# A Mamba scan kernel on eight cores: softplus's clamp moved to GpSimd, its series summed in a PSUM bank of the decay ring

## The diff under test

`sp_exp` is |v|'s exponential, `sp_small` the clamped one. The clamp becomes a GpSimd instruction at GpSimd's turn 10. The square is written to a bank of the decay ring, which now counts 17 turns a period (16 decays and one turn for the sums, behind turn 11); ScalarE issues the square in its turn 8. The three sums on VectorE move from behind turn 9 to behind turn 11, and each of them now reads or writes that bank.

```diff
-DT_AT, SOFTPLUS_EXP_AT, SOFTPLUS_CLAMP_AT, SOFTPLUS_LOG_AT, SOFTPLUS_SUM_AT, DT_X_AT = 5, 5, 7, 7, 9, 14
+DT_AT, SOFTPLUS_EXP_AT, SOFTPLUS_CLAMP_AT, SOFTPLUS_LOG_AT, DT_X_AT = 5, 5, 10, 7, 14
+SUM_AFTER = 11
+RING = NS + 1
+def ring_at(m, n):
+    return m * RING + n + (n > SUM_AFTER)
+def sum_at(m):
+    return m * RING + SUM_AFTER + 1
...
                 nc.scalar.activation(u[:, d % 2, :], u[:, d % 2, :], ACT.Ln, bias=past_split[:, 0:1]).then_inc(s_ssq, 1)
+            def softplus_square(i, d):
+                m = i * ND + d
                 act.wait_ge(s_scl, m + 1)
-                nc.scalar.activation(sp_exp[:], sp_small[:], ACT.Square, scale=SERIES_SCALE,
+                bank_free(sum_at(m - 1))
+                nc.scalar.activation(p_da[sum_at(m - 1) % RD][:], sp_small[:], ACT.Square, scale=SERIES_SCALE,
                                      bias=series_mid[:, 0:1]).then_inc(s_ssq, 1)
...
+            def bank_free(at):
+                at -= RD
+                m, n = at // RING, at % RING
+                if n == SUM_AFTER + 1 and m == NCH * ND - 1:
+                    bank_free(at)
+                elif n == SUM_AFTER + 1:
+                    act.wait_ge(s_dt, m + 2)
+                elif at >= 0 and n - (n > SUM_AFTER) in BY_DVE:
+                    act.wait_ge(s_stv, m * NDV + BY_DVE.index(n - (n > SUM_AFTER)) + 1 + C_STV)
+                elif at >= 0:
+                    act.wait_ge(s_scan, m * NS + n - (n > SUM_AFTER) + 1 + C_SCAN)
...
-                        if n < NS - RD:
-                            decay(i, d, n + RD)
-                        elif after[0] < NCH:
-                            decay(*after, n + RD - NS)
+                        m = i * ND + d
+                        refill(m, n + (n > SUM_AFTER) + RD)
+                        if n == SUM_AFTER:
+                            refill(m, SUM_AFTER + 1 + RD)
...
             def softplus_sum(i, d):
                 m = i * ND + d
+                p_sum = p_da[sum_at(m - 1) % RD][:]
                 dve.wait_ge(s_ssq, 2 * m + 3)
-                nc.vector.scalar_tensor_tensor(out=sp_small[:], in0=sp_exp[:], scalar=SERIES_REST, in1=sp_small[:],
+                nc.vector.scalar_tensor_tensor(out=p_sum, in0=p_sum, scalar=SERIES_REST, in1=sp_small[:],
                                                op0=ALU.add, op1=ALU.mult).then_inc(s_ssm, 1)
                 dve.wait_ge(s_ssm, 2 * m + 1)
-                nc.vector.scalar_tensor_tensor(out=sp_small[:], in0=u[:, d % 2, :], scalar=log_split[:, 0:1], in1=sp_small[:],
+                nc.vector.scalar_tensor_tensor(out=p_sum, in0=u[:, d % 2, :], scalar=log_split[:, 0:1], in1=p_sum,
                                                op0=ALU.subtract, op1=ALU.add).then_inc(s_ssm, 1)
                 dve.wait_ge(s_ssm, 2 * m + 2)
                 dve.wait_ge(s_dtr, m + 1)
-                nc.vector.tensor_tensor(dt[:, d % 2, :], dt[:, d % 2, :], sp_small[:], ALU.add).then_inc(s_dt, 1)
+                nc.vector.tensor_tensor(dt[:, d % 2, :], dt[:, d % 2, :], p_sum, ALU.add).then_inc(s_dt, 1)
...
-                        if n == SOFTPLUS_CLAMP_AT and after[0] < NCH:
-                            softplus_clamp(*after)
-                        if n == SOFTPLUS_SUM_AT and after[0] < NCH:
+                        if n == SUM_AFTER and after[0] < NCH:
                             softplus_sum(*after)
...
+            def softplus_clamp(i, d):
+                m = i * ND + d
+                pool.wait_ge(s_sex, 3 * m + 2)
+                pool.wait_ge(s_dt, m)
+                nc.gpsimd.tensor_scalar(sp_small[:], sp_exp[:], LOG_SPLIT, None, ALU.min).then_inc(s_scl, 1)
...
+                        if n == SOFTPLUS_CLAMP_AT and (d < ND - 1 or i + 1 < NCH):
+                            softplus_clamp(*((i, d + 1) if d < ND - 1 else (i + 1, 0)))
```

More of the change, by code:

```diff
@@ L643, in copy_y, with refill @@
                 nc.scalar.activation(yt_s[:], p_yt[(d + 1) % 2][:], ACT.Copy).then_inc(s_yts, 1)
+            def bank_free(at):
[9 more added lines that the diff above has]
+                    act.wait_ge(s_scan, m * NS + n - (n > SUM_AFTER) + 1 + C_SCAN)
             def decay(i, d, n):
-                m, before = i * ND + d, (n - RD) % NS
+                m = i * ND + d
                 if n == 0:
                     act.wait_ge(s_dt, m + 1)
[L650 to L654, removed]
-                    .then_inc(s_exp, 1)
+                bank_free(ring_at(m, n))
+                nc.scalar.activation(p_da[ring_at(m, n) % RD][:], dt[:, d % 2, :], ACT.Exp, scale=neg_a[:, d, n:n + 1])\
+                    .then_inc(s_exp, 1)
+            def refill(m, at):
+                if at == SUM_AFTER + 1:
+                    if m + 1 < NCH * ND:
+                        softplus_square((m + 1) // ND, (m + 1) % ND)
+                    return
+                m, at = m + at // RING, at % RING
+                if at == SUM_AFTER + 1:
+                    refill(m, at)
+                elif m < NCH * ND:
+                    decay(m // ND, m % ND, at - (at > SUM_AFTER))
             def pack_heads():
@@ L671, in keep_state @@
                 act.wait_ge(s_hcv, m * NDV + k + 1 + C_HCV)
-                nc.scalar.activation(state_v[:, d, k:k + 1], p_da[n % RD][:, CH - 1:CH], ACT.Copy).then_inc(s_stv, 1)
+                nc.scalar.activation(state_v[:, d, k:k + 1], p_da[ring_at(m, n) % RD][:, CH - 1:CH], ACT.Copy)\
+                    .then_inc(s_stv, 1)
             def keep_state_h(i, d, n):
@@ L732, in _ @@
             softplus_log(0, 0)
+            softplus_square(0, 0)
             for n in range(RD):
@@ L870, in softplus_sum @@
                 dve.wait_ge(s_dtr, m + 1)
-                nc.vector.tensor_tensor(dt[:, d % 2, :], dt[:, d % 2, :], sp_small[:], ALU.add).then_inc(s_dt, 1)
+                nc.vector.tensor_tensor(dt[:, d % 2, :], dt[:, d % 2, :], p_sum, ALU.add).then_inc(s_dt, 1)
             def scan(i, d, n):
                 m, e = i * ND + d, (i * ND + d) * NS + n
-                psum = p_da[n % RD][:]
+                psum = p_da[ring_at(m, n) % RD][:]
                 dve.wait_ge(s_exp, e + 1 + NS)
@@ L902, in times_c @@
                     dve.wait_ge(s_cl[n // 4], i * 16 + 16)
-                nc.vector.tensor_tensor(hc_v[:, (m * NDV + k) % RV, :], cc[:, BY_C.index(n), :], p_da[n % RD][:], ALU.mult)\
-                    .then_inc(s_hcv, 1)
+                nc.vector.tensor_tensor(hc_v[:, (m * NDV + k) % RV, :], cc[:, BY_C.index(n), :],
+                                        p_da[ring_at(m, n) % RD][:], ALU.mult).then_inc(s_hcv, 1)
             def input_stats(c):
@@ L963, in _ @@
                 first_convolution(t)
-            softplus_clamp(0, 0)
             softplus_sum(0, 0)
@@ L1051, in times_c @@
                     .then_inc(s_hcg, 1)
+            def softplus_clamp(i, d):
+                m = i * ND + d
+                pool.wait_ge(s_sex, 3 * m + 2)
+                pool.wait_ge(s_dt, m)
+                nc.gpsimd.tensor_scalar(sp_small[:], sp_exp[:], LOG_SPLIT, None, ALU.min).then_inc(s_scl, 1)
+            softplus_clamp(0, 0)
             dt_x(0, 0)
```

## What the kernel has to compute

```python
dt = jax.nn.softplus(jnp.einsum('blr,dr->bld', dt, dt_w) + dt_b)
A = -jnp.exp(A_log)
def step(h, inp):
    dt_t, B_t, C_t, x_t = inp
    dA = jnp.exp(dt_t[:, :, None] * A[None])
    dBx = (dt_t * x_t)[:, :, None] * B_t[:, None, :]
    h = dA * h + dBx
    y_t = jnp.einsum('bdn,bn->bd', h, C_t)
    return (h, y_t)
```

## Baseline

| | before |
|---|---|
| time, median of 3 runs | 1895.58 us (1891.53 to 1896.12) |
| span of the profiled execution | 1901.2 us (slowest core; all cores 1879.6 to 1901.2) |
| TensorE matmul busy | 1506.3 us (79%) |
| VectorE (DVE) busy | 1638.0 us (86%) |
| ScalarE (ACT) busy | 1237.9 us (65%) |
| GpSimd (POOL) busy | 1292.2 us (68%) |

### One profiled run, no edit

The page is one execution under the profiler, slowest core; times in us unless marked ns, Lnnn a source line. Parts: engine busy times, 40 slices in busy tenths (PEclk is TensorE's granted clock), DMA queues, the critical chain, the costliest instruction groups (busy, mean ns, idle before and its releaser), DMA issues. The chain is left out here.

```text
span 1901.2 us, 23750 instructions; the slowest of 8 cores (1879.6 to 1901.2 us)
## 1 busy us (share of the span) xinstructions
PE 1506.3 (79%) x7312; PEld 938.4 (49%) x7312; DVE 1638.0 (86%) x1814; ACT 1237.9 (65%) x3011; POOL 1292.2 (68%) x697
## 2 busy tenths in 40 slices
PE   1969986888688868886888779886999766675996
PEld 0335544454445545454555445444555545554774
DVE  5368899999999899989999899989989989885665
ACT  1456887677767877687678867786677646643331
POOL 0057788788878778787887878787787868862000
PEclk9867898989898989899898989898888776678999
DMA  6170107011710152013400351026010612101011
GB/s 214 48 229 18 39 34 239 28 45 34 226 42 12 67 165 87 28 65 119 129 34 34 108 165 40 34 71 202 28 45 34 223 37 66 51 23 62 17 50 42
DMA packets 40893, 153.67 MB, mean 81 GB/s; under 512 B 6629, under 2 KB 6853, under 8 KB 34366
## 3 DMA queue, kind: packets, MB, share of 16 engines
q1 hardware_dynamic: 40190, 149.00, 24.5%
q0 software_dynamic: 576, 3.15, 0.5%
HBM read 114.64 MB, written 35.13 MB: 79 GB/s over the span
## 5 line engine op out<-in xcount | busy, mean ns | idle before, releaser
L1039 POOL TENSOR_TENSOR dbx<-u,bb 128x1024 f32<-128x1024 f32 x384 | 913.7, 2394 | 8.0 <-DVE h L893 6.7
L654 ACT ACTIVATE p_da<-dt,neg_a 128x512 f32<-128x512 f32 x768 | 529.5, 690 | 11.5 <-DVE dt L871 2.3
L893 DVE TENSOR_TENSOR_SCAN h<-p_da,state_h,dbx 128x512 f32<-128x512 f32 x384 | 485.0, 1269 | 40.3 <-ACT p_da L654 23.0
L1050 POOL TENSOR_TENSOR h<-h,cc 128x512 f32<-128x512 f32 x240 | 305.1, 1271 | 304.5 <-ACT state_h L678 234.5
L883 DVE TENSOR_TENSOR_SCAN p_da<-p_da,state_v,dbx 128x512 f32<-128x512 f32 x384 | 482.2, 1275 | 0.9 <-issue 0.9
L1196 PE MATMUL p_yt<-ident,hc_v 128*128 128x128 f32 x1536 | 266.3, 305 | 75.9 <-DVE hc_v L903 75.8
L1196 PEld LDWEIGHTS p_yt<-ident,hc_v 128*128 128x128 f32 x1536 | 212.7, 159 | 197.8 <-DVE hc_v L903 110.3
L1124 PE MATMUL p_g<-xs,win 128*128 128x512 f32 x576 | 294.8, 638 | 8.5 <-ACT xs L563 4.6
L672 ACT ACTIVATE state_v<-p_da 128x1 f32<-128x1 f32 x384 | 66.1, 172 | 306.6 <-DVE hc_v L903 306.4
L903 DVE TENSOR_TENSOR hc_v<-cc,p_da 128x512 f32<-128x512 f32 x384 | 252.7, 668 | 1.8 <-PE p_yt L1196 1.8
L1235 PE MATMUL p_yt<-ident,h 128*128 128x128 f32 x576 | 103.4, 310 | 133.7 <-ACT hct L697 116.7
(11 more groups left out here) (166 smaller groups left out, 2028.6 us busy)
## 6 DMA issues: line engine op xcount, KB each, us to landing
bb<-bc_spill SPq DMA_DIRECT2D x32, 1024.0 KB, 13.0
cc<-bc_spill SPq DMA_DIRECT2D x16, 1024.0 KB, 9.7
xc_spill<-xc SPq DMA_DIRECT2D x24, 512.0 KB, 2.7
z_spill<-zt SPq DMA_DIRECT2D x24, 512.0 KB, 4.0
xj<-xc_spill SPq DMA_DIRECT2D x48, 256.0 KB, 4.1
zj<-z_spill SPq DMA_DIRECT2D x48, 256.0 KB, 2.6
xc<-in_x SPq DMA_DIRECT2D x9, 768.0 KB, 9.0
cc<-bc_spill SPq DMA_DIRECT2D x8, 768.0 KB, 11.1
```

The source lines that it names most:

```text
L654: nc.scalar.activation(p_da[n % RD][:], dt[:, d % 2, :], ACT.Exp, scale=neg_a[:, d, n:n + 1])\
L893: nc.vector.tensor_tensor_scan(h[:, k, :], psum, dbx[:, e % RB, :], state_h[:, d, k:k + 1], ALU.mult, ALU.add).then_inc(s_scan, 1)
L1039: nc.gpsimd.tensor_tensor(dbx[:, (m * NS + n) % RB:(m * NS + n) % RB + PB, :], both, bb[:, n:n + PB, :], ALU.mult)\
L1050: nc.gpsimd.tensor_tensor(h[:, at, :], h[:, at, :], cc[:, BY_C.index(n), :], ALU.mult)\
```

## A guess before measuring

VectorE was taken to bound the kernel: it loses 3.2 us a period, about 150 us over 48 periods, less 45 us taken back for new waits. The gain near 105 us gives 1790 us, range 1748 to 1850.

## On the chip

New time over old: 0.9237, so faster.

| | before | after |
|---|---|---|
| time, median of 5 runs | 1895.58 us (1887.0 to 1904.57) | 1751.68 us (1742.97 to 1807.97) |
| ratio | | 0.9237, 95% interval 0.9196 to 0.9279 |
| span of the profiled execution | 1901.2 us | 1749.1 us |
| one period, from the first sums' starts | 33.16 us | 30.07 us |

A period is the distance between the starts of the first and the last first sum, divided by 47: (1662.7 - 104.0) / 47 before, (1512.5 - 99.2) / 47 after. The gain is 143.9 us in the medians; 3.09 us a period over 48 periods are 148 us.

The account below looks back on a forecast made before the run.

Parts of the forecast that it names:

- VectorE sets the pace: From 300 to 1500 us VectorE is busiest, 1118 of 1200 us, against 984 for TensorE and 956 for GpSimd.
- The clamp saves 1.65 us, the sums 0.55, 0.33 and 0.64 us: On VectorE, the clamp leaves and the sums stop waiting for GpSimd at SBUF: 3.2 us a period together.
- the four terms: VectorE's savings a period: 1.65 us from the clamp, 0.55, 0.33 and 0.64 us from the three sums.
- GpSimd gains at most the 1.27 us of its two-input forms: The clamp added to GpSimd takes it from 26.5 to about 27.8 us a period, against VectorE's 30.
- GpSimd's wait for dt can grow: GpSimd's wait, taken as 112 us in all, can grow because the sums come two turns later.
- TensorE fills 90% of the period: With TensorE at 27 us a period, VectorE's gate should wait longer for it than the present 1.1 us a period.
- the three items (GpSimd, the gate, the ring): GpSimd's load and dt wait, the gate's TensorE wait, ScalarE's lost bank: together 0.9 us a period taken back, 45 us.
- ScalarE has one bank less ahead: In the decay ring, ScalarE has one bank less ahead while the sums wait; part of 0.9 us a period taken back.
- The other side: Late GpSimd clamp holds ScalarE's square and decays; VectorE waits over 3.5 us a period: about 1910 us; chance of slower 0.08.

## Review

### Why the prediction was right, and where it missed

The main cause of the measured gain of 144 us (1895.6 to 1751.7 us, ratio 0.9237) is that VectorE no longer waits for GpSimd inside its softplus instructions: they cost it 5.32 us a period before and 2.13 us after. Before, the clamp (the minimum with a constant) and the three sums had all operands in SBUF and took 1.65, 1.25, 1.08 and 1.34 us; with an operand in PSUM the sums take 0.69, 0.76 and 0.69 us, and the clamp is gone from VectorE. A kernel that kept all four on VectorE and gave each an operand in PSUM (for which the clamp came three turns later) had a ratio of 0.9342 and 2.79 us for the four instead of 5.32 us. The move of the clamp to GpSimd adds the last per cent, and it brought that only with the sums in the PSUM bank: with the clamp on GpSimd and the sums left in SBUF the kernel took 1899 to 1927 us beside 1903 to 1914 us of before.

- **VectorE sets the pace.** Right. Its time fell by 3.2 us a period, and the period by 3.09 us (33.16 to 30.07 us).
- **The clamp saves 1.65 us, the sums 0.55, 0.33 and 0.64 us by waiting for GpSimd no more.** Right in the sum: the sums saved 0.56, 0.32 and 0.66 us. Right in the cause as well: before, 49 of the 144 sums took over 1 us, and all 49 ended 0.54 to 0.56 us after the end of a GpSimd instruction. The prediction added the four terms as if each could be had by itself. They can't. With the sums in SBUF the clamp's move was worth nothing, because GpSimd then put an instruction between each two sums (5.37 us for the three). With the sums in the bank it was worth 0.8 us: a kernel with the clamp back on VectorE, from SBUF to SBUF, had a period of 30.89 us, the change has 30.07 us. The total came out because the change does both.
- **GpSimd gains at most the 1.27 us of its two-input forms.** Wrong: the clamp takes 1.49 us there, longer than a form with two inputs. The Trainium skill's page "GPSIMD Engine Reference", section "Engine selection", has one-input elementwise work on GpSimd at roughly line rate and two-input work about twice as slow as on VectorE. The trace agrees for two inputs (1.27 us against 0.69 us at best on VectorE) and not for one (1.49 us against 0.43 us at best), and the measurement decides. GpSimd got 0.26 us a period back, as its `dbx` no longer wait for VectorE.
- **GpSimd's wait for dt can grow, as the sums come two turns later.** It didn't: from 500 to 1400 us there is none. The 112 us that the prediction takes for this wait were misread: 103.6 us of them are the one wait at the start of the kernel, and 8.8 us in 14 waits are all that the periods had.
- **TensorE fills 90% of the period, so the gate's wait grows.** Hardly: it is 1.2 us a period, 1.1 before. It is one of the three items (GpSimd, the gate, the ring) for which the forecast took back 0.9 us a period in one sum, without a share for each. That sum is the term that was mis-sized. TensorE's busy time a period fell, from 984 / 1200 of 33.16 us, 27.2 us, to 1029 / 1200 of 30.07 us, 25.8 us, at a granted clock of 0.92 instead of 0.90.
- **ScalarE has one bank less ahead.** Not seen as a cost: scans on VectorE waited for decays 15.3 us in 1000 us before (the form that writes `h`) and 12.0 us in 900 us after. VectorE's idle time was (1200 - 1118) / 1200 of 33.16 us, 2.3 us a period, and is (1200 - 1104) / 1200 of 30.07 us, 2.4 us: what the prediction took back as 0.9 us a period (45 us) measured 0.1 us, and this made the forecast 38 us too careful.
- **The other side: the clamp comes late and ScalarE stands at the square.** It was far off: the square waited for the clamp 3.3 us in all. But GpSimd's filling does cost, just beyond this change and by another way. One more GpSimd instruction of 1.49 us a period, which nobody waited for, raised the ratio to 0.9450, 41 us of the 1916.5 us of before on that chip. The square did not wait for it (2.3 us in all); the scans waited for their decays, 31.8 us instead of 12.4 us in 900 us. Which step carries the delay from GpSimd to the decays stays open.

### What to carry to other kernels

When an elementwise VectorE instruction of one shape has a mean well above its minimum (here 1.65 against 0.43 us), look at what GpSimd runs when it ends; if both of its inputs lie in SBUF, or a one-input form runs from SBUF to SBUF, give it an operand in PSUM before thinking of moving it. Moving work from VectorE to GpSimd freed nothing here as long as what stayed on VectorE still met GpSimd: do the PSUM operand first (ratio 0.934 here), then the move (0.924). And watch how full GpSimd becomes: here it was busy in 92% of the time after the change, and 1.49 us a period more on it made the period 0.81 us longer.

### What the runs showed of the hardware that was not expected

- The waiting works in both directions and in whole instructions: with the clamp on GpSimd and the sums in SBUF, the sums took 1.18, 1.84 and 2.36 us in the mean, and at the place looked at GpSimd's instructions between them took 1.72 us instead of 1.27 and 2.79 instead of 2.36. How often they meet does not follow GpSimd's busy share: in the kernel before with the clamp moved to GpSimd it was 79% (943 of 1200 us) and the sums took 5.12 us together, in the kernel before itself 80% (956 us) and 3.67 us.
- The clamp from SBUF to SBUF on VectorE takes 0.43 us at best and 4.7 us at worst, to PSUM 0.66 to 0.70 us. The form that is faster by itself was the slower one here.
- A one-input `tensor_scalar` on GpSimd takes 1.49 us for 128x512 fp32, a two-input `tensor_tensor` 1.27 us.
- TensorE's granted clock from 300 to 1500 us was 0.90 before, 0.92 after, a mean between its levels of 1.2 and 2.4 GHz (0.5 and 1.0), while TensorE was busy 984 and 1029 of these 1200 us. Over the whole kernel it was 0.87 to 0.90 on the eight cores before and 0.92 to 0.95 after.
